# A cosine product that reads its queries from PSUM, biases in three bf16 parts, and fewer small vector steps in a top-k attention

## The chip, the cores and the metric

The kernel runs on one core of a Trainium2 chip. The core has TensorE (matrix products, written to PSUM), VectorE, ScalarE and GpSimd (elementwise work; GpSimd reads and writes SBUF only), and SyncE, which issues transfers between the chip's HBM and the core's SBUF. The engines run at the same time and meet by semaphores. The metric is the device time of one execution in microseconds (us).

## What is computed

A small language model tower: token embedding, a top-k attention layer, a mixture of experts, a cosine attention layer, and a block-sparse feed-forward layer, on 8 rows of 512 tokens with 256 features each.

```python
h = tok(x)                                     # U * s @ Vt, gathered
h = h + attn(layernorm(h))                     # 16 heads of 16; of 512 scores a row the 153 largest are kept, then softmax
h = h + ffn(layernorm(h))                      # 8 experts, 2 a token, and a shared one
h = h + cos_attn(layernorm(h))                 # below
h = h + blocks(layernorm(h))                   # 16 blocks of 64, 4 a token

def cos_attn(query):                           # query: [L=8, N=512, E=256]
    qn = _ln(query, g1, b1)
    q = relu(_phm(qn, qA, qS, qb))             # _phm(x, A, S, b) = x @ W(A, S) + b, W is 256 x 256
    k = relu(_phm(query, kA, kS, kb))
    v = _phm(query, vA, vS, vb)
    # per position n and head of 16 features, over the 8 rows l:
    # weight(l, l') = (q_l . k_l') * cos(angle_l - angle_l'),  out_l = sum weight * v_l' / max(sum weight, 1e-6)
    out = _ln(attn + qn, g2, b2)
    return _phm(out, oA, oS, ob) + out
```

The attention of `cos_attn` runs over the first axis, so that each of the 512 positions attends among its own 8 rows.

## The kernel before

The program is a row of stages with a barrier between two of them: embedding, the projections of the top-k attention (`qkv`), the attention itself (`attend`), its output projection, the router and the experts (`moe`), the cosine attention (`cos_attention`) and the feed-forward layer (`tail`). Each engine's program is written out by hand, in the order in which it runs; nothing is scheduled by a planner.

**`attend`.** 128 pairs of a row of the batch and a head are worked off two by two, in 64 slots. A slot is four tiles of 128 queries by 512 keys for each of the two. TensorE writes the scores to PSUM (L551); VectorE copies them to SBUF and takes the largest (L795); ScalarE counts by sign and sum how many scores of a row lie above a threshold (L687), three times, and VectorE moves the threshold by small instructions on [128, 8] (L800 to L932, L972 to L1021). With the last threshold VectorE masks a tile and finds in `need` how many too many are kept (L788). TensorE recomputes the scores with the mask pushed down (L579). VectorE takes the 8 largest of the rest (L935, L942, L946, L967, L975, L981), limits them to as many as `need` says, and replaces these in the tile (L960, L1001). The limit is a tile `lim` [128, 8 tiles, 8]: L926 compares the rank with `need`, L941 and L958 make of 0 and 1 a very low and a very high number, for tiles 0 to 3 and 4 to 7, and L956 and L993 take the minimum with `best`. `Steps` is a helper for VectorE: `did` counts a semaphore up when an instruction is done, `after` waits for that count. Some slots call `rare_rows`, which repeats a round in place. TensorE, ScalarE and VectorE work on three slots at the same time; TensorE turns the replaced tiles (L597) and ScalarE takes exponents (L694).

**`moe`.** Eight units of the shared expert, 39 groups of 256 tokens, eight shared units. For a group SyncE fetches the rows, TensorE transposes them, VectorE takes them over (`take_turned`, L1525 to L1527, for group k only once the rows of group k−4 are back in HBM), TensorE makes two products (L1345, L1358), VectorE scales the result (`keep_group`, L1539), and GpSimd sends it to HBM by two indirect transfers (L1408). Ahead of them GpSimd fetches the weights of group k+4 (L1392). Behind groups 5, 11, 17 and 23 GpSimd does one part of the weights of the cosine attention (`build_phm`, L1197 and L1202). SyncE loads the biases of these weights early in the stage, one row each.

**`cos_attention`.** The 32 tiles n are numbered by sequence tile `it` (0 to 3) and row l (0 to 7). TensorE makes a projection as two f32 products of 256 columns (L1607) and an f32 product of the bias row with ones (L1608). Queries and keys of a tile have one semaphore, ScalarE moves both to SBUF through a ReLU (L1643), and those of the next sequence tile are made ahead, one tile for each of the loop's steps. The values of a sequence tile are made at its start, 8 projections (L1652 copies them). VectorE's `score(it, k, l)` multiplies the queries of row l with the keys of all 8 rows (L1679, 2048 elements a partition, both inputs in SBUF), sums by head (L1682), applies the cosines and divides (L1685 to L1693). GpSimd multiplies the weights with the values (L1667, the tile `cos_mix`), TensorE sums the 8 products (L1631), and `collect` adds the sum to the row (L1700), two steps later.

## Time and profile before

| | |
|---|---|
| time, median of 3 runs | 3605.45 us (3598.81 to 3635.01) |
| the profiled execution, its own time | 3610.61 us |
| its span, first to last instruction | 3608.8 us |
| mean granted clock of TensorE | 0.835 of full |
| busy: TensorE, VectorE, ScalarE, GpSimd | 76%, 68%, 48%, 13% of the span |

Busy time by stage, in us:

| stage | stretch | TensorE | VectorE | ScalarE | GpSimd | granted clock |
|---|---|---|---|---|---|---|
| `attend` | 424 to 2165 | 1323 | 1599 | 1411 | 63 | 0.82 |
| experts' groups | 2440 to 2717 | 274 | 64 | 62 | 136 | 1.00 |
| norms ahead of the cosine loop | 2797 to 2858 | 33 | 53 | 20 | 0 | 0.53 |
| cosine loop | 2858 to 3226 | 306 | 284 | 33 | 125 | 0.89 |
| `tail` | 3226 to 3608 | 339 | 166 | 74 | 0 | 0.92 |

A busy time is the sum of the durations of an engine's instructions. An instruction that waits inside itself for something that another engine holds counts as busy. The rows below name instructions by their line, their operation and the tiles that they write and read ("out<-in"), with partitions x elements.

### The profile page before, as it was taken

Reading aid. Unit: us, or ns where it says so; the run is one execution under the profiler, and the core shown is the slowest. Engines: PE = TensorE matmul, PEld = TensorE weight load, DVE = VectorE, ACT = ScalarE, POOL = GpSimd, SP = SyncE. Lnnn points to the kernel's source line nnn. Section 1 sums busy time; section 2 is a strip of 40 time slices with the busy share of each in tenths; the row PEclk is TensorE's granted clock in tenths of the full one; section 3 lists DMA queues with packets and bytes.
Section 4 is the critical chain, followed back from the end, with each engine's and each line's share of the span. In section 5 each row is a group of like instructions: output and inputs, shape, how many; then the busy total and the mean of one; then the engine's idle time right before and its main releaser. Section 6 shows DMA issues by size and latency. Waiting matters only on the chain. (4 is left out here: it accounts for less than half of the span.)

```text
span 3608.8 us, 50847 instructions
## 1 busy us (share of the span) xinstructions
PE 2757.4 (76%) x12839; PEld 1626.6 (45%) x12976; DVE 2447.3 (68%) x8231; ACT 1724.0 (48%) x4295; POOL 472.6 (13%) x630
## 2 busy tenths in 40 slices
PE   4177567787787787777777785689999688857999
PEld 2155323333333333333333333568887466545565
DVE  1144499898999899899999995412224688885342
ACT  1122388788887888777888870112222211001221
POOL 3011100000000000000000000163641033320000
PEclk9777688787878879788887987579999699877999
DMA  5822301010110110110110003135663000000000
GB/s 100 143 88 88 107 18 30 20 33 21 29 33 17 34 33 23 28 33 17 33 33 17 22 10 105 38 139 168 209 213 109 1 1 1 1 27 1 18 12 18
DMA packets 130561, 187.01 MB, mean 52 GB/s; under 512 B 22633, under 2 KB 98872, under 8 KB 125129
## 3 DMA queue, kind: packets, MB, share of 16 engines
q1 hardware_dynamic: 116793, 125.13, 12.7%
q0 software_dynamic: 13456, 58.89, 4.9%
q14 instruction: 259, 2.12, 0.2%
q8 instruction: 53, 0.87, 0.1%
HBM read 126.91 MB, written 68.32 MB: 54 GB/s over the span
## 5 line engine op out<-in xcount | busy, mean ns | idle before, releaser
L687 ACT ACTIVATE sgn<-X,nthr 128x512 bf16<-128x512 f32 x1024 | 722.9, 707 | 110.8 <-DVE nthr L886 109.0
L551 PE MATMUL psS_at<-k_ring,q_ring 128*128 (+1 forms) x959 | 427.2, 497 | 226.0 <-DVE Z L1001 115.1
L551 PEld LDWEIGHTS psS_at<-k_ring,q_ring 128*128 (+1 forms) x1024 | 105.9, 108 | 649.9 <-issue 558.1
L694 ACT ACTIVATE PT<-psT_at 128x512 f32<-128x512 f32 x512 | 291.0, 590 | 217.3 <-PE psT_at L603 210.6
L795 DVE TENSOR_SCALAR_CACHE_REDUCE X<-psS_at 128x512 f32<-128x512 f32 x512 | 336.8, 687 | 49.2 <-PE psS_at L551 36.8
L687 ACT ACTIVATE sgn<-X,thr 128x512 bf16<-128x512 f32 x512 | 363.0, 712 | 13.8 <-DVE X L795 12.3
L788 DVE TENSOR_SCALAR_CACHE_REDUCE M<-X,thr 128x512 bf16<-128x512 f32 x512 | 360.1, 742 | 0.0
L579 PE MATMUL psS_at<-M,push 128*128 128x512 bf16 x512 | 232.1, 453 | 140.1 <-DVE Z L960 139.8
L597 PE MATMUL psT_at<-turn,Z 128*128 128x128 bf16 x2048 | 251.4, 259 | 38.9 <-ACT PT L694 19.2
L597 PEld LDWEIGHTS psT_at<-turn,Z 128*128 128x128 bf16 x2048 | 194.2, 119 | 174.0 <-issue 96.6
L600 PE MATMUL psT_at<-maxT,pick 24*128 24x128 bf16 x2048 | 241.0, 249 | 0.0
L615 PE MATMUL psO_at<-PT,v_now 128*32 128x512 f32 x1024 | 235.9, 602 | 0.2
L748 POOL TENSOR_TENSOR low<-floor,top 128x8 f32<-128x8 f32 x64 | 13.0, 203 | 1595.2 <-DVE X L795 1595.2
L603 PE MATMUL psT_at<-q_ring,k_ring 128*128 (+1 forms) x448 | 206.0, 460 | 0.0
L1631 PE MATMUL psSum_cos<-cos_mix,ident 128*128 128x256 f32 x512 | 149.3, 456 | 60.0 <-POOL cos_mix L1667 60.0
L687 ACT ACTIVATION_READ_ACCUMULATOR sgn<-X,nthr 128x1 f32 x1024 | 191.1, 187 | 0.0
L1001 DVE MATCH_REPLACE8 Z<-best,psS_at 128x512 bf16<-128x512 f32 x256 | 174.1, 680 | 0.0
L1385 ACT ACTIVATE hidden<-psH_moe,ring_w 128x256 f32<-128x256 f32 x156 | 65.5, 471 | 224.1 <-PE psH_moe L1345 224.1
L1667 POOL TENSOR_TENSOR cos_mix<-cos_v,cos_a 128x2048 f32<-128x2048 f32 x32 | 125.5, 3922 | 352.5 <-DVE cos_a L1693 288.3
L960 DVE MATCH_REPLACE8 Z<-best,psS_at 128x512 bf16<-128x512 f32 x256 | 171.3, 681 | 0.0
L600 PEld LDWEIGHTS psT_at<-maxT,pick 24*128 24x128 bf16 x2048 | 136.2, 105 | 72.6 <-issue 41.1
L1679 DVE TENSOR_TENSOR cos_prod<-cos_q,cos_k 128x2048 f32<-128x2048 f32 x32 | 135.2, 4224 | 34.5 <-ACT cos_k L1643 32.4
(354 smaller groups left out, 5043.7 us busy)
## 6 DMA issues: line engine op xcount, KB each, us to landing
q_ring<-q_parts SPq DMA_DIRECT2D x256, 64.0 KB, 2.4
k_ring<-k_parts SPq DMA_DIRECT2D x256, 64.0 KB, 2.3
moe_in<-empty_row SPq DMA_DIRECT2D x1, 10062.0 KB
group_rows<-moe_in SPq DMA_DIRECT2D x39, 258.0 KB, 5.2
v_rows<-v_stage SPq DMA_DIRECT2D x8, 1024.0 KB, 4.3
v_now<-v_rows SPq DMA_DIRECT2D x32, 256.0 KB, 3.7
moe_rows<-moe_out SPq DMA_DIRECT2D x8, 1024.0 KB, 8.0
q_parts<-parts SPq DMA_DIRECT2D x16, 384.0 KB, 2.6
```

The lines of the kernel that those rows point to most:

```text
L551: return nc.tensor.matmul(psS[:, i, :], flat(ring[0][:, bass.ds(r, 1), i * P:(i + 1) * P]), flat(ring[1][:, bass.ds(r, 1), :]), start=True ...
L579: nc.tensor.matmul(psS[:, i, :], push[:], M[:, ST * u + i, :], start=False, stop=True).then_inc(s["pushed"], 1)
L597: nc.tensor.matmul(out[:, i * P:(i + 1) * P], Z[:, u, i, j * P:(j + 1) * P], turn[:], start=(i == 0), stop=False, skip_group_check=True)
L600: nc.tensor.matmul(out[:, i * P:(i + 1) * P], pick[LO:LO + PARTS, ST * u + i, :], maxT[LO:LO + PARTS, par, :], start=False, stop=False, sk ...
L603: nc.tensor.matmul(out, flat(ring[1][:, bass.ds(r, 1), j * P:(j + 1) * P]), flat(ring[0][:, bass.ds(r, 1), :]), start=False, stop=True, sk ...
L615: mm = nc.tensor.matmul(psO[at:at + 2 * HD, :], v_now[:, 2 * par + u, j, :], PT[:, u, j, :], start=(j == 0), stop=(j == ST - 1), skip_grou ...
L687: nc.scalar.activation(sgn[:, 1 if which else 0, ST * u + i, :], X[:, held, ST * u + i, :], ACT.Sign, bias=bias, accum_out=cnt[:, which, S ...
L694: nc.scalar.activation(PT[:, u, j, :], psT[:, j % 2, :], ACT.Exp).then_inc(s["exped"], 1)
L788: nc.vector.tensor_scalar(M[:, at, :], X[:, held, at, :], thr[:, at:at + 1], float(KEEP), ALU.is_gt, ALU.subtract, accum_out=need[:, at:at ...
L795: nc.vector.tensor_scalar(X[:, held, at, :], psS[:, i, :], 1.0, None, ALU.mult, ALU.max, accum_out=top[:, par, at:at + 1]).then_inc(s["cop ...
L960: nc.vector.match_replace(Z[:, 0, i, :], best[:, i, :], psS[:, i, :], -BIG).then_inc(s["replaced"], 1)
L1001: nc.vector.match_replace(Z[:, 1, i, :], best[:, ST + i, :], psS[:, i, :], -BIG).then_inc(s["replaced"], 1)
```

## The change

Three parts.

1. **Cosine attention.** Queries stay in PSUM. They have their own two banks `psQ` and their own semaphore `asked`; keys have `psK`. The product is a scalar-tensor-tensor that takes the maximum with zero and multiplies, reads the queries from PSUM, and counts `multiplied`. Queries are made two steps ahead instead of eight; ScalarE moves only keys and values. 
2. **Biases.** Each bias of queries, keys and values is split on GpSimd, once, into three bf16 parts whose sum is the f32 value; the bias product is one bf16 product of [3, 128] ones with [3, 256] parts. The split stands in `moe` behind group 24.
3. **Attention.** The square of a distance and the product of two distances are one instruction, with a broadcast input. The limit is `need * 2 BIG − (rank + 0.5) * 2 BIG`, one fused instruction for four tiles, and the minimum is fused with a maximum with −BIG. A slot has 46 counted steps instead of 49.

```diff
-                    st.did("q1", nc.vector.tensor_tensor(sq_d[:], dist[:, 1, :], dist[:, 1, :], ALU.mult))
                     st.did("e", nc.vector.tensor_tensor(gap[:], dist[:, 0, :], dist[:, 1, :], ALU.subtract))
-                    st.did("pr", nc.vector.tensor_tensor(wish[:], dist[:, 0, :], dist[:, 1, :], ALU.mult))
+                    st.did("pr", nc.vector.tensor_tensor(signs[:], dist[:, 0:2, :], dist[:, 1:2, :].to_broadcast((P, 2, NT)), ALU.mult))
...
-                    st.did("below", nc.vector.tensor_tensor(lim[:], ranks, needs8, ALU.is_lt))
+                    st.did("below", nc.vector.scalar_tensor_tensor(lim[:, 0:ST, :], needs8[:, 0:ST, :], 2 * BIG, ranks[:, 0:ST, :], ALU.mult, ALU.subtract))
...
                     v.wait_ge(s["over"], START + h + 1)
+                    v.wait_ge(s["pushed"], tile(h, 0, 3))
...
-                    st.after("below")
-                    v.wait_ge(s["pushed"], tile(h, 0, 3))
-                    st.did("lim0", nc.vector.tensor_scalar(lim[:, 0:ST, :], lim[:, 0:ST, :], 2 * BIG, -BIG, ALU.mult, ALU.add))
...
-                    st.did("chosen0", nc.vector.tensor_tensor(best[:, 0:ST, :], best[:, 0:ST, :], lim[:, 0:ST, :], ALU.min))
+                    st.did("chosen0", nc.vector.scalar_tensor_tensor(best[:, 0:ST, :], lim[:, 0:ST, :], -BIG, best[:, 0:ST, :], ALU.max, ALU.min))
                     st.after("chosen0")
-                    st.did("lim1", nc.vector.tensor_scalar(lim[:, ST:NT, :], lim[:, ST:NT, :], 2 * BIG, -BIG, ALU.mult, ALU.add))
+                    st.did("below1", nc.vector.scalar_tensor_tensor(lim[:, ST:NT, :], needs8[:, ST:NT, :], 2 * BIG, ranks[:, ST:NT, :], ALU.mult, ALU.subtract))
...
+def split_phm_bias(nc, pool, m, prod, part):
+    whole = m.phm_bias[:, 0:3, :].rearrange("p x d -> p (x d)")
+    out = m.bias_parts[:].rearrange("p x d -> p (x d)")
+    left = prod[0:3, 0:2, :].rearrange("p x e -> p (x e)")[:, 0:3 * D]
+    nc.gpsimd.memset(m.ones3[:], 1.0)
+    src = whole
+    for j in range(3):
+        nc.gpsimd.tensor_copy(part[:, j, :], src)
+        pool.drain()
+        if j < 2:
+            nc.gpsimd.tensor_tensor(left, src, part[:, j, :], ALU.subtract)
+            pool.drain()
+            src = left
+    for j in range(3):
+        nc.gpsimd.tensor_scalar(part[:, j, :] if j else out, part[:, j, :], m.ident[0:3, j:j + 1], None, ALU.mult)
+    pool.drain()
+    for j in range(1, 3):
+        nc.gpsimd.tensor_tensor(out, out, part[:, j, :], ALU.add)
+        pool.drain()
...
+                if k == 6 * PHM:
+                    split_phm_bias(nc, pool, m, phm_prod, bias_part)
...
-                    return nc.tensor.matmul(out, m.ones[0:1, :], bias[:, x, :], start=False, stop=True)
+                    return nc.tensor.matmul(out, m.ones3[:], m.bias_parts[:, x, :], start=False, stop=True)
...
+                def keys(n):
+                    if n >= 2:
+                        pe.wait_ge(s["kept"], START + n - 1)
+                    projection(1, psK[:, n % 2, 0:D], m.xT, n).then_inc(s["made"], 1)
+
+                def queries(n):
+                    if n >= 2:
+                        pe.wait_ge(s["multiplied"], START + n - 1)
+                    projection(0, psQ[:, n % 2, 0:D], qnT, n).then_inc(s["asked"], 1)
...
                 for n in range(BATCH):
-                    queries_keys(n)
+                    keys(n)
+                queries(0)
+                queries(1)
...
                         if it < SEQ_TILES - 1:
-                            queries_keys(n + BATCH)
+                            keys(n + BATCH)
+                        if n + 2 < TILES:
+                            queries(n + 2)
...
-                    nc.vector.tensor_tensor(prod[:], Q[:, l:l + 1, :].to_broadcast((P, BATCH, D)), K[:, k, :, :], ALU.mult)
+                    v.wait_ge(s["asked"], START + it * BATCH + (l + 1))
+                    nc.vector.scalar_tensor_tensor(prod[:], psQ[:, l % 2:l % 2 + 1, 0:D].to_broadcast((P, BATCH, D)), 0.0, K[:, k, :, :],
+                                                   ALU.max, ALU.mult).then_inc(s["multiplied"], 1)
```

The second square and product of distances (L972 and L973), the second half's minimum (L993) and the limits in `rare_rows` are changed in the same way.

Three places of the engines' programs. VectorE's program of a slot of the attention, from the threshold's step to the copy of a distance, before (`lim` is the limit, `best` the 8 largest, `flags` and `code` tell of rare rows):

```order
L919 TENSOR_TENSOR upd_moves<-upd_far,step 128x8
L922 TENSOR_TENSOR upd_gap<-upd_gap,upd_slope 128x8 [waits attend_small]
L926 TENSOR_TENSOR lim<-rank,need 128x64 [waits attend_pushed,attend_small]
L930 COPY_PREDICATED upd_moves<-upd_flips,upd_gap 128x8
L932 TENSOR_TENSOR nthr<-nthr,upd_moves 128x8 [waits attend_small]
L935 MAX best<-psS_at 128x8 x2
L937 SCALAR_TENSOR_TENSOR flags<-psX_at,flag_weights 1x24 [waits attend_over]
L941 TENSOR_SCALAR lim<-lim 128x32 [waits attend_pushed,attend_small]
L942 MAX best<-psS_at 128x8
L945 TENSOR_REDUCE code<-flags 1x1 [waits attend_over_read]
L946 MAX best<-psS_at 128x8
L949 COPY upd_partner<-dist 128x8 [waits attend_small]
```

The same place in the changed kernel:

```order
L918 TENSOR_TENSOR upd_moves<-upd_far,step 128x8
L921 TENSOR_TENSOR upd_gap<-upd_gap,upd_slope 128x8 [waits attend_small]
L925 SCALAR_TENSOR_TENSOR lim<-need,steep_ranks 128x32 [waits attend_pushed,attend_small]
L929 COPY_PREDICATED upd_moves<-upd_flips,upd_gap 128x8
L931 TENSOR_TENSOR nthr<-nthr,upd_moves 128x8 [waits attend_small]
L934 MAX best<-psS_at 128x8 x2
L937 SCALAR_TENSOR_TENSOR flags<-psX_at,flag_weights 1x24 [waits attend_pushed,attend_over]
L939 MAX best<-psS_at 128x8
L942 TENSOR_REDUCE code<-flags 1x1 [waits attend_over_read]
L943 MAX best<-psS_at 128x8
L946 COPY upd_partner<-dist 128x8 [waits attend_small]
```

The limit is half as wide, the instruction that rescaled it is gone, and its wait for `pushed` stands one instruction earlier. Later in the slot the square of a distance (L973) is dropped in the same way as L898: both products are one instruction on 128x16.

TensorE in the cosine loop, behind the first sequence tile's value projections, up to the first sum and a little beyond, before:

```order
L1607 MATMUL psQK_cos<-W_phm,qnT 128x256 [waits cos_kept]
L1607 MATMUL psQK_cos<-W_phm,qnT 128x256
L1608 MATMUL psQK_cos<-phm_bias,ones 128x256
L1607 MATMUL psQK_cos<-W_phm,xT 128x256 x2
L1608 MATMUL psQK_cos<-phm_bias,ones 128x256
L1631 MATMUL psSum_cos<-cos_mix,ident 128x256 [waits cos_mixed]
L1631 MATMUL psSum_cos<-cos_mix,ident 128x256 x7
L1607 MATMUL psQK_cos<-W_phm,qnT 128x256 [waits cos_kept]
L1607 MATMUL psQK_cos<-W_phm,qnT 128x256
```

The same place in the changed kernel:

```order
L1630 MATMUL psK_cos<-W_phm,xT 128x256 [waits cos_kept]
L1630 MATMUL psK_cos<-W_phm,xT 128x256
L1631 MATMUL psK_cos<-phm_bias_parts,ones 128x256
L1630 MATMUL psQ_cos<-W_phm,qnT 128x256 [waits cos_multiplied]
L1630 MATMUL psQ_cos<-W_phm,qnT 128x256
L1631 MATMUL psQ_cos<-phm_bias_parts,ones 128x256
L1662 MATMUL psSum_cos<-cos_mix,ident 128x256 [waits cos_mixed]
L1662 MATMUL psSum_cos<-cos_mix,ident 128x256 x7
```

The key's projection comes first, the query's is for the tile two steps ahead and waits for a product of VectorE; the bias pass has other inputs.

GpSimd's queue in the experts, behind the sends of group 24, before:

```order
L1392 DMA ring_w<-w_rows,expert_row 128x2052 [waits moe_made]
L1408 DMA moe_out<-group_out,goes 8192x256 [waits moe_y_kept]
L1408 DMA moe_out<-group_out,goes 8192x256
L1392 DMA ring_w<-w_rows,expert_row 128x2052 [waits moe_made]
L1408 DMA moe_out<-group_out,goes 8192x256 [waits moe_y_kept]
```

The same place in the changed kernel, from the second send of group 24:

```order
L1428 DMA moe_out<-group_out,goes 8192x256
L1208 MEMSET ones 3x128
L1211 CAST bias_part<-phm_bias 3x768
L1214 TENSOR_TENSOR phm_prod<-phm_bias,bias_part 3x768
L1211 CAST bias_part<-phm_prod 3x768
L1214 TENSOR_TENSOR phm_prod<-phm_prod,bias_part 3x768
L1211 CAST bias_part<-phm_prod 3x768
L1218 ISA
L1218 TENSOR_SCALAR phm_bias_parts<-bias_part,ident 3x768
L1218 TENSOR_SCALAR bias_part<-bias_part,ident 3x768 x2
L1221 TENSOR_TENSOR phm_bias_parts<-phm_bias_parts,bias_part 3x768 x2
L1412 DMA ring_w<-w_rows,expert_row 128x2052 [waits moe_made]
```

The split stands ahead of the fetch of weights for group 29 and the sends of group 25.

## Rows read from the trace of the kernel before

**Rows 1.** stretches: start:end, us, busy PE PEld DVE ACT POOL, PEclk, DMA share, GB/s

```profile
1000.00:1100.00 100.00, 76.73 (x411) 32.66 (x416) 91.36 (x374) 84.05 (x220) 3.96 (x20) 0.82 0.11 30
...
2886.00:3228.00 342.00, 278.43 (x992) 195.19 (x990) 285.14 (x296) 28.06 (x82) 125.48 (x32) 0.88 0.00 1
```

**Rows 2.** groups by form, attention's VectorE: line, tiles, shapes, busy us, mean ns, idle

```profile
L795 DVE TENSOR_SCALAR_CACHE_REDUCE X<-psS_at 128x512 f32<-128x512 f32 x512 | 336.8, 687 | 49.2 <-PE psS_at L551 36.8 <-DVE thr L1021 7.4 <-issue 3.0
...
L926 DVE TENSOR_TENSOR lim<-rank,need 128x64 f32<-128x64 f32 x64 | 14.4, 224 | 2.9
```

**Rows 3.** timeline, VectorE, a slot of the attention: start us, us, what

```profile
1250.24 0.17 DVE L898 TENSOR_TENSOR upd_sq<-dist 128x8 f32<-128x8 f32 x1
1250.32 0.16 DVE L899 TENSOR_TENSOR upd_gap<-dist 128x8 f32<-128x8 f32 x1
...
1252.23 0.22 DVE L926 TENSOR_TENSOR lim<-rank,need 128x64 f32<-128x64 f32 x1
1252.37 0.16 DVE L930 COPY_PREDICATED upd_moves<-upd_flips,upd_gap 128x8 f32<-128x8 int32 x1
```

**Rows 4.** timeline, GpSimd around group 24 of the experts

```profile
2636.35 4.94 POOL L1202 TENSOR_TENSOR W_phm<-W_phm,phm_prod 128x512 f32<-128x512 f32 x4 [1.61 <-issue]
...
2646.05 1.00 POOL L1392 DMA_INDIRECT ring_w<-w_rows,expert_row  x1 [0.30 <-issue]
...
2648.67 0.99 POOL L1408 DMA_INDIRECT moe_out<-group_out,goes  x1 [0.30 <-issue]
```

**Rows 5.** timeline, expert groups 28 and 29: VectorE's take, then TensorE

```profile
2652.45 0.17 DVE L1525 CAST goes<-group_rows 128x2 int32<-128x2 f32 x1 [2.02 <-DMA moe_out<-group_out,goes]
...
2656.90 3.62 PE L1345 MATMUL psH_moe<-group_xT,ring_w 128*128 128x256 f32 x16
```

**Rows 6.** groups by form, GpSimd: line, tiles, shapes, busy us, mean ns, idle

```profile
L1667 POOL TENSOR_TENSOR cos_mix<-cos_v,cos_a 128x2048 f32<-128x2048 f32 x32 | 125.5, 3922 | 352.5 <-DVE cos_a L1693 288.3 <-ACT cos_v L1652 55.8 <-PE psSum_cos L1631 8.4
...
L1202 POOL TENSOR_TENSOR W_phm<-W_phm,phm_prod 128x512 f32<-128x512 f32 x12 | 14.8, 1267 | 4.9 <-issue 4.9
...
L750 POOL CAST max_parts<-low 128x8 bf16<-128x8 f32 x64 | 12.2, 191 | 8.4
```

**Rows 7.** timeline, VectorE and GpSimd in the cosine loop

```profile
2941.62 5.33 DVE L1679 TENSOR_TENSOR cos_prod<-cos_q,cos_k 128x2048 f32<-128x2048 f32 x1
...
2951.21 3.68 POOL L1667 TENSOR_TENSOR cos_mix<-cos_v,cos_a 128x2048 f32<-128x2048 f32 x1 [6.41 <-DVE cos_a L1693]
2951.39 0.40 DVE L1700 TENSOR_TENSOR query<-query,psSum_cos 128x256 f32 x1
2951.71 5.33 DVE L1679 TENSOR_TENSOR cos_prod<-cos_q,cos_k 128x2048 f32<-128x2048 f32 x1
```

**Rows 8.** timeline, VectorE and GpSimd, first and later sequence tiles

```profile
2886.33 2.29 DVE L1679 TENSOR_TENSOR cos_prod<-cos_q,cos_k 128x2048 f32<-128x2048 f32 x1 [32.35 <-ACT cos_k L1643]
...
2973.14 2.27 DVE L1679 TENSOR_TENSOR cos_prod<-cos_q,cos_k 128x2048 f32<-128x2048 f32 x1
...
2985.32 3.68 POOL L1667 TENSOR_TENSOR cos_mix<-cos_v,cos_a 128x2048 f32<-128x2048 f32 x1 [20.34 <-ACT cos_v L1652]
...
2985.65 3.50 DVE L1693 TENSOR_TENSOR cos_a<-cos_a,cos_den 128x128 f32<-128x128 f32 x1
...
3224.61 0.42 DVE L1700 TENSOR_TENSOR query<-query,psSum_cos 128x256 f32 x1 [8.85 <-PE psSum_cos L1631]
```

**Rows 9.** timeline, TensorE: first projection, its bias, the next; a sum of eight

```profile
2858.60 1.10 PE L1607 MATMUL psQK_cos<-W_phm,qnT 128*128 128x256 f32 x4 [0.93 <-PEq L207]
...
2859.63 0.69 PE L1608 MATMUL psQK_cos<-phm_bias,ones 1*128 1x256 f32 x2
...
2860.26 1.13 PE L1607 MATMUL psQK_cos<-W_phm,xT 128*128 128x256 f32 x4
...
2965.03 6.35 PE L1631 MATMUL psSum_cos<-cos_mix,ident 128*128 128x256 f32 x16 [3.19 <-POOL cos_mix L1667]
...
3002.70 3.72 PE L1631 MATMUL psSum_cos<-cos_mix,ident 128*128 128x256 f32 x16
```

More of the change, by code:

```diff
@@ L52 @@
          'active', 'made', 'y_free', 'y_kept', 'back0', 'back1', 'back2', 'back3', 'summed'],
- 'cos': ['v_made', 'v_kept', 'sum_made', 'loaded', 'built', 'made', 'kept', 'scored', 'mixed', 'summed', 'norm'],
+ 'cos': ['v_made', 'v_kept', 'sum_made', 'loaded', 'built', 'made', 'kept', 'scored', 'mixed', 'summed', 'multiplied', 'asked', 'norm'],
  'tail': ['small', 'w_loaded', 'normed', 'turned', 'moved', 'projected', 'added_out', 'vars', 'root', 'centred', 'logits', 'read',
@@ L479, in attend @@
         far_d = sb("upd_far", [P, NT])
+        signs = sb("upd_signs", [P, 2, NT])
         mv = sb("upd_moves", [P, 3, NT])
@@ L812, in round_in_place @@
                     at = ST * u + i
-                    nc.vector.tensor_tensor(best[:, at, :], best[:, at, :], lim[:, at, :], ALU.min)
+                    nc.vector.scalar_tensor_tensor(best[:, at, :], lim[:, at, :], -BIG, best[:, at, :], ALU.max, ALU.min)
                 v.drain()
@@ L1704, in _ @@
                         it = pair * 2 + k
[L1705 removed]
+                        v.wait_ge(s["kept"], START + BATCH * (it + 1))
                         for l in range(BATCH):
```

53 lines of the change are left out of this document (25 added, 28 removed).

## Prediction

> **What bounds the kernel now.** I read the busy line in 40 slices first, then the busy time by stretches, then each stretch from its own timeline. The kernel is a row of stages with a barrier between them, so a saving counts only where its own stage is bound. Three stages are touched: the top-k attention (424 to 2165 us), the experts (2440 to 2717 us) and the cosine loop (2858 to 3226 us).
>
> In the attention VectorE is busy 91 of 100 us, TensorE 77 and ScalarE 84 [rows 1]. VectorE's queue is the bound: in a slot (two heads; 64 of them in 1741 us, 27 each) its instructions start one behind the other. It does wait at some slots' start for TensorE's scores, 36.8 us in all over 512 tiles [rows 2].
>
> In the cosine loop VectorE is busy 285 of 342 us [rows 1], but part of that is no work. The product L1679 takes 2.29 us with GpSimd idle [rows 8], and 5.33 us in the steady loop, where GpSimd's `mix` (3.68 us) has started 0.5 us earlier: it ends at 2954.89, and 2.29 us later is 2957.2, just where the product ends (2951.71 + 5.33) [rows 7]. So the product first waits for GpSimd. L1693, 128 elements from two SBUF tiles, shows the same lock: 3.50 us behind a `mix` [rows 8]. L1700, with one input in PSUM and one in SBUF, starts during the same `mix` and takes 0.40 us [rows 7]. A step of the loop is 10.09 us (2941.62 to 2951.71) [rows 7].
>
> In the experts TensorE is busy without a gap (274 of 277 us by the table). GpSimd sends each group's rows off and is also given side work.
>
> **The change part by part.**
>
> *Cosine product.* It now reads the queries from PSUM, as L1700 reads its second input. A step loses 5.33 − 2.29 = 3.04 us, to 7.05 us. The form (scalar-tensor-tensor, 2048 elements, first input in PSUM) is not in the trace. Bounds: 2.29 us as the plain product of the same size [rows 8]; 5.33 us if the SBUF input still goes through what GpSimd holds [rows 7]. I take 2.29, because L1700 is nearest in its kinds of input. The Trainium skill (SBUF — State Buffer, "Who interferes with whom") says that a VectorE instruction with at most one SBUF input, outside the two-port modes, does not contend with GpSimd; by that rule the stage gains the 89 us below, without it 25. L1700's row agrees.
>
> *Projections.* A projection takes 1.66 us, 0.63 of it the f32 bias pass [rows 9]. In bf16 it is one record in place of two. Bounds: 0 and 0.63 (nothing gained). I take 0.25, a half of the two records' price and a little less: a projection is 1.28 us.
>
> *Prologue.* Before, 16 projections precede the first product: 2858.60 to 2886.33, 27.7 us [rows 8, 9]. Now it is 8 keys and one query: 9 × 1.28 + 0.45 for ScalarE = 12.0 us. Gain 15.7.
>
> *First sequence tile*, from its first product. The values are kept at 9 more projections = 11.6 us, so the first `mix` runs 11.6 to 15.3. The second score's L1693 (due at 12.6) waits for it, as at 2985.65, and ends at 15.6. A score alone is a step less the row work between scores (0.32 for L1700 [rows 7], as much for its moments), 6.41. So 6.41 (third score), 0.33 + 6.41 (fourth), four steps of 7.05: the last score ends at 57.0. Then `mix` 3.8, the sum 3.7 [rows 9], VectorE's close of the tile 1.8: 66.3 us. Before it was 2973.14 − 2886.33 = 86.8 [rows 8]. Gain 20.5.
>
> *Later tiles.* Before, (3224.61 − 2973.14) / 3 = 83.8 each [rows 8]. The values were late: the first `mix` began 12.2 us after the first product (2985.32 − 2973.14) [rows 8]; eight shorter projections bring it to 9.0. It then holds up the second score by 1.4 us instead of 3.2. Sum: 14.2 (two scores), 6.41, 0.33 + 6.41, 4 × 7.05, 9.3 for the close = 64.9. The last has 1.7 us of its close behind 3224.61: 63.2. Gains 18.9, 18.9, 20.6. All: 15.7 + 20.5 + 58.4 = 94.6. The last sum of a tile may start after idle time of TensorE; the first tile's took 6.35 us so, not 3.72 [rows 9]. Four such cost 10.6, so the bound below is 84. I take 89.
>
> Cover: TensorE's step is two projections and a sum, 2 × 1.28 + 3.7 = 6.3 us, under VectorE's 7.05. With a bias pass of 0.63 it is 7.0: just level, the prologue and values are later by 3 to 4 us each, and the stage gains about 78. The new wait is the product's for `asked`. Query n+2 is issued behind sum n−1, which ends 7.5 us after score n−1; with a key ahead of it, it is there about 10 us after that score, and is wanted after 14.8. Query n+2's own wait, `multiplied` for product n, has long been met. Behind it in TensorE's queue stands sum n, which VectorE wants only after score n+2. ScalarE loses 32 copies that nothing waits for once the prologue is over.
>
> *Small steps of the attention.* Per slot: L898 and L973 go; each costs 0.08 us from start to start [rows 3], as their busy time overlaps the next instruction's. L941 (0.08) goes. L926, 64 wide, 0.14 us to the next start [rows 3], becomes 32 wide: about 0.10. L958 is replaced by one of its width, the min by a max-min of its width: nothing. Sum 0.28 us × 64 = 18 us. Bounds: 0.20 (if the wider product of signs and the two fused forms cost a little more), of which the waits on TensorE could absorb a third: 9 us; above, 0.35 with the rare rounds' shorter limits: 22 us. Three of the four steps stand ahead of the replacements for which TensorE waits, so TensorE comes earlier too. I take 16.
>
> *GpSimd's split of the biases.* New: a memset, 3 casts, 2 subtractions, 3 scalings, 2 additions, all 768 wide and with drains, behind group 24's two sends, where GpSimd is already late from the build behind group 23. It next fetches at 2646.05 and sends group 25 until 2649.7 [rows 4]; the send lands, and VectorE takes group 29 at 2652.45 and is done by 2653.3; TensorE wants that at 2656.90 [rows 5]. So 3.6 us are covered; the rest stalls TensorE, the bound. Price: two-input 768 wide, between 3.68 × 768/2048 = 1.4 us and 1.267 × 1.5 = 1.9 [rows 6, 7]: four at 1.7 = 6.8. The one-input six lie between 0.19 [rows 6] and the same 1.9; I take 1.0 = 6.0. Drains, nine, from nothing to the 1.61 seen once in a build [rows 4], at 0.2: 1.8. Together 14.6, bounds 8 and 28. Stall: 14.6 − 3.6 = 11 us, bounds 4 and 24. The skill (GPSIMD Engine Reference, 4.1 Engine selection) has one-input work near line rate and two-input work about twice slower than VectorE; by that the six cost about 5 and the sum is 10. No row here shows it.
>
> **Sum.** −89 − 16 + 11 = −94. Against the profiled execution, 3610.6 us (span 3608.8): 3516.6. The median of the runs shown is 3605.45, 0.14% below it: 3511.
>
> **The rivals.**
> A. *The product still waits for GpSimd* (the SBUF input is now the second one; in L1700 it is the first). Then the steps stay at 10.09, and only prologue and values gain: 15.7 + 3 × 3 = 25. −25 − 16 + 11 = −30: 3575. Against it stands L1700; for it, that no row has this order of inputs beside a running `mix`.
> B. *The split costs its upper bound and the attention absorbs its part*: −84 − 9 + 24 = −69, 3536. For it: GpSimd has not yet run a scaling of this kind, and a first use may cost more than its work.
> C. *TensorE becomes the bound at its lower clock; slower.* At 1.2 GHz sum and projections double: 12.6 us a step against 10.09 now. Over 28 steps +68, the later values' 24 projections 24 × (2.56 − 1.66) = +22, prologue 9 × 2.56 − 27.7 = −5, with −16 and +11: +80, 3686. It decides once about six tenths of the loop run at the lower clock (94 us to lose, 5.5 a step lost to the forecast's 7.05). Against it: the granted clock is 0.88 of full in the loop [rows 1] at 7 us of work in 10; now it is 6.3 in 7.05, so less idle.
> D. *Nothing from the attention, half from the loop* (an unseen wait for a query each step, about 1.5 us): −45 + 11: 3572.
>
> **How the numbers follow.** Forecast 0.70, B 0.13, A 0.09, D 0.05, C 0.03. The likeliest alone spans 3492 (−95, −22, +4) to 3530 (−84, −9, +18); to hold 8 in 10 the range takes in B and stops short of A: 3492 to 3545. About 1%, 36 us, is what a measurement of this kernel tells from none. Faster by over 1%: forecast, B and a little of A: 0.88. Within 1%: most of A, D: 0.09. Slower: 0.03.
>
> **What would show it.** L1679's successor at 2.3 us throughout, GpSimd's `mix` at 3.7 and never 5.7, steps of 7.0 us; first product 12 us behind the first projection; bias pass 0.25 us; a slot of the attention 0.25 us shorter; one gap of some 11 us in TensorE behind group 28, none elsewhere in the experts. Wrong if: the product is bimodal again, VectorE waits for psQ, TensorE's clock falls in the loop, or the slots stay as long with more wait on TensorE's scores.

## The result, and the profile after

| | before | after |
|---|---|---|
| median of the runs | 3604.7 us (3598.81 to 3635.01, 4 runs) | 3495.33 us (3490.25 to 3496.91, 4 runs) |
| the profiled execution, span | 3610.61, 3608.8 | 3496.91, 3495.1 |
| mean granted clock of TensorE | 0.835 | 0.844 |

The ratio is 0.9672, 95% interval 0.9617 to 0.9727: 118 us, where 94 were forecast. The ratio stands for means, and one of the four executions before took 3635 us; the medians differ by 109 and the two profiled executions by 113.7 us. 3495 lies in the range of 3492 to 3545, but 0.9672 × 3605.45 = 3487 lies below it. Without the one long execution the ratio of the means is 0.970, which gives 3497, just inside. Either way the gain was 15 to 24 us larger than the sum.

The span, cut at instructions that both kernels have (us; the attention from the first to the last minimum of tiles 0 to 3, the experts from the first to the last scaling of a group):

| stretch | before | after | difference | forecast |
|---|---|---|---|---|
| start to the first copy of scores | 424.4 | 421.4 | −3.0 | 0 |
| first copy to first minimum | 41.5 | 41.6 | 0 | 0 |
| attention | 1690.5 | 1657.0 | −33.5 | −16 |
| to the experts | 298.4 | 295.9 | −2.5 | 0 |
| experts | 281.8 | 299.9 | +18.1 | +11 |
| last scaling to the first cosine product | 149.7 | 133.5 | −16.2 | −15.7 |
| first to last product | 318.7 | 245.2 | −73.5 | with the next row −73 |
| from the last product on | 403.8 | 400.6 | −3.2 | |

From the profile's page of the changed kernel, the costliest groups (columns as in [rows 2], both shapes together for L1365):

```profile
L797 DVE TENSOR_SCALAR_CACHE_REDUCE X<-psS_at 128x512 f32<-128x512 f32 x512 | 336.6, 686 | 44.6 <-PE psS_at L553 33.6
...
L1365 PE MATMUL psH_moe<-group_xT,ring_w 128*128 128x256 f32 x624 | 143.9, 384 | 18.2 <-issue 18.2
L1697 POOL TENSOR_TENSOR cos_mix<-cos_v,cos_a 128x2048 f32<-128x2048 f32 x32 | 117.8, 3682 | 267.4 <-ACT cos_v L1682 170.9
L1662 PE MATMUL psSum_cos<-cos_mix,ident 128*128 128x256 f32 x512 | 125.7, 401 | 31.5 <-POOL cos_mix L1697 31.5
```

GpSimd's mix (L1697) takes 3682 ns in the mean and 3.69 us at most, where [rows 6] has 3922: none of the 32 is held up by a product any more. TensorE now stands idle for 18.2 us ahead of L1365, 15.2 of them in one gap; before, the longest such gap in the experts was 1.3 us. By form, in the stretch 2700 to 3300:

```profile
L1710 DVE SCALAR_TENSOR_TENSOR cos_prod<-psQ_cos,cos_k 128x2048 f32<-128x2048 f32 x32 | 73.0, 2283 | 18.4 <-PE psQ_cos L1631 16.1 <-issue 2.3
...
L1631 PE MATMUL psK_cos<-phm_bias_parts,ones 3*128 3x256 bf16 x32 | 8.9, 278 | 0.0
```

The product L1710 takes 2283 ns in the mean and 2.29 at most, all 32 of them. Before, 12 of the 32 (the first three of each sequence tile) took 2.3 us and the other 20 took 5.33 to 5.66, 4224 in the mean [rows 7, 8]. The step, from the timeline of GpSimd and VectorE (start, duration):

```profile
2878.51 3.68 POOL L1697 TENSOR_TENSOR cos_mix<-cos_v,cos_a 128x2048 f32<-128x2048 f32 x1 [2.97 <-DVE cos_a L1725]
...
2878.69 0.41 DVE L1732 TENSOR_TENSOR query<-query,psSum_cos 128x256 f32 x1
2879.01 2.28 DVE L1710 SCALAR_TENSOR_TENSOR cos_prod<-psQ_cos,cos_k 128x2048 f32<-128x2048 f32 x1
...
2885.99 2.28 DVE L1710 SCALAR_TENSOR_TENSOR cos_prod<-psQ_cos,cos_k 128x2048 f32<-128x2048 f32 x1
```

Answering to [rows 7]: the product at 2879.01 starts 0.5 us after a mix that runs until 2882.19, and still ends at 2881.29. The next starts 6.98 us later, 10.09 before. Beginning and end of the cosine attention, TensorE and VectorE, answering to [rows 8, 9]:

```profile
2837.73 1.10 PE L1630 MATMUL psK_cos<-W_phm,xT 128*128 128x256 f32 x4 [0.93 <-PEq L207]
2838.77 0.28 PE L1631 MATMUL psK_cos<-phm_bias_parts,ones 3*128 3x256 bf16 x1
...
2849.25 2.29 DVE L1710 SCALAR_TENSOR_TENSOR cos_prod<-psQ_cos,cos_k 128x2048 f32<-128x2048 f32 x1 [16.12 <-PE psQ_cos L1631]
...
3110.58 0.42 DVE L1732 TENSOR_TENSOR query<-query,psSum_cos 128x256 f32 x1 [8.39 <-PE psSum_cos L1662]
```

2837.73 to 2849.25 is 11.5 us for nine projections, where sixteen took 27.7. A bias pass is one record of 0.28 us, 0.20 to the next start.

The split of the biases on GpSimd, and what VectorE (L1547, group 29) and TensorE do at that time, answering to [rows 4, 5]:

```profile
2605.96 0.99 POOL L1428 DMA_INDIRECT moe_out<-group_out,goes  x1 [0.30 <-issue]
2606.93 0.19 POOL L1208 MEMSET ones<- 3x128 bf16 x1
2607.08 0.81 POOL L1211 CAST bias_part<-phm_bias 3x768 bf16<-3x768 f32 x1
2610.11 1.63 POOL L1214 TENSOR_TENSOR phm_prod<-phm_bias,bias_part 3x768 f32<-3x768 f32 x1 [2.22 <-issue]
...
2615.68 2.20 POOL L1218 TENSOR_SCALAR phm_bias_parts<-bias_part,ident 3x768 bf16<-3x768 bf16 x1 [0.24 <-issue]
2617.88 4.37 POOL L1218 TENSOR_SCALAR bias_part<-bias_part,ident 3x768 bf16<-3x768 bf16 x2
2622.40 3.38 POOL L1221 TENSOR_TENSOR phm_bias_parts<-phm_bias_parts,bias_part 3x768 bf16<-3x768 bf16 x2
2626.58 1.05 POOL L1412 DMA_INDIRECT ring_w<-w_rows,expert_row  x1 [0.80 <-issue]
2627.93 1.02 POOL L1428 DMA_INDIRECT moe_out<-group_out,goes  x1 [0.30 <-issue]
2629.26 0.99 POOL L1428 DMA_INDIRECT moe_out<-group_out,goes  x1 [0.30 <-issue]
...
2632.67 0.17 DVE L1547 CAST goes<-group_rows 128x2 int32<-128x2 f32 x1 [20.90 <-DMA moe_out<-group_out,goes]
...
2617.82 0.60 PE L1349 MATMUL psX_moe<-ident,group_rows 128*128 128x128 f32 x4
2633.64 6.07 PE L1365 MATMUL psH_moe<-group_xT,ring_w 128*128 128x256 f32 x16 [15.22 <-issue]
```

The split begins at 2606.9 and GpSimd comes back to the transfers at 2626.58, 19.6 us later. The sends of group 25 are out at 2630.3, VectorE takes group 29 at 2632.67, and TensorE, done with the transposes of 2617.82, starts its next product at 2633.64 after 15.2 us of idleness. That product then takes 6.07 us; the same one before took 3.62 [rows 5]. The windows of the gap and of the 7 us behind it (columns as in [rows 1]) show why:

```profile
2620.00:2633.60 13.60, 0.00 (x0) 0.00 (x0) 0.83 (x3) 0.00 (x0) 10.98 (x10) 0.55 0.33 101
2633.60:2640.50 6.90, 6.86 (x21) 5.63 (x22) 1.71 (x5) 1.59 (x4) 3.52 (x4) 0.65 0.97 356
```

The granted clock was 0.55 of full while TensorE stood still, and 0.65 in the stretch behind, busy 6.86 of 6.90 us: mostly 1.2 GHz, not 2.4.

VectorE's first and last minimum of tiles 0 to 3 in the attention, after:

```profile
463.00 0.19 DVE L953 SCALAR_TENSOR_TENSOR best<-lim,best 128x32 f32<-128x32 f32 x1 [0.97 <-DVE upd_partner L946]
...
2119.96 0.19 DVE L953 SCALAR_TENSOR_TENSOR best<-lim,best 128x32 f32<-128x32 f32 x1 [0.42 <-DVE best L943]
```

and before:

```profile
465.89 0.19 DVE L956 TENSOR_TENSOR best<-best,lim 128x32 f32<-128x32 f32 x1 [0.60 <-DVE upd_partner L949]
...
2156.34 0.19 DVE L956 TENSOR_TENSOR best<-best,lim 128x32 f32<-128x32 f32 x1 [0.73 <-DVE best L946]
```

1656.96 against 1690.45 us. This stretch repeats: in the seven traces with the changed attention (this one, and those of kernels below that leave it as it is) it lies between 1652.0 and 1658.2 us. The instructions whose removal was priced make up about half of the difference; the experiments below look for the other half.

### The profile page after: what moved, and what is told of

Read it like the earlier page. It is cut to its first block and busy times, and to the rows that moved or that the text cites. A ratio compares the mean times of both kernels' runs of the same rounds, so it can differ in the third digit from the quotient of the medians.

```text
span 3495.1 us, 50391 instructions
## 1 busy us (share of the span) xinstructions
PE 2681.6 (77%) x12743; PEld 1587.1 (45%) x12880; DVE 2360.5 (68%) x8033; ACT 1713.2 (49%) x4263; POOL 478.9 (14%) x641
## 5 line engine op out<-in xcount | busy, mean ns | idle before, releaser
L581 PE MATMUL psS_at<-M,push 128*128 128x512 bf16 x512 | 218.6, 427 | 129.5 <-DVE Z L957 129.3
L750 POOL TENSOR_TENSOR low<-floor,top 128x8 f32<-128x8 f32 x64 | 12.9, 202 | 1562.1 <-DVE X L797 1562.1
L602 PEld LDWEIGHTS psT_at<-maxT,pick 24*128 24x128 bf16 x2048 | 134.9, 104 | 71.8 <-issue 39.5
L1365 PE MATMUL psH_moe<-group_xT,ring_w 128*128 128x256 f32 x624 | 143.9, 384 | 18.2 <-issue 18.2
L1697 POOL TENSOR_TENSOR cos_mix<-cos_v,cos_a 128x2048 f32<-128x2048 f32 x32 | 117.8, 3682 | 267.4 <-ACT cos_v L1682 170.9
L1662 PE MATMUL psSum_cos<-cos_mix,ident 128*128 128x256 f32 x512 | 125.7, 401 | 31.5 <-POOL cos_mix L1697 31.5
```

Of the source, the lines that this page charges most:

```text
L581: nc.tensor.matmul(psS[:, i, :], push[:], M[:, ST * u + i, :], start=False, stop=True).then_inc(s["pushed"], 1)
L602: nc.tensor.matmul(out[:, i * P:(i + 1) * P], pick[LO:LO + PARTS, ST * u + i, :], maxT[LO:LO + PARTS, par, :], start=False, stop=False, sk ...
```

## The experiments

Twelve kernels ran, on three chips, each beside the kernel before on its chip (medians there 3620, 3606 and 3600 us). So ratios and stretches of the traces are compared, not times across chips.

**Parts alone.** The first kernel has the attention's edits and nothing else.

> The kernel before with the attention's part of the change alone. In the two traces the last limit's minimum of the attention stands 33.4 us closer to its first one, against 16 to 18 us forecast. Theory P (the small steps really bring twice the time of the instructions left out): 3604.7 - 33 - 2 = about 3570, and in its profile the attention from the first to the last minimum takes 1657 us. Theory Q (half of those 33 us is chance of the two profiled executions, since the granted clock in the attention's first quarter was 0.79 in one and 0.81 in the other): -17 us, about 3588, 1673 us.

Ratio 0.9906 (0.9871 to 0.9941), 34 us, and 1652.0 us between first and last minimum. Theory P holds, Q is out.

The second has everything but the attention's edits.

> The change without its attention part: cosine product, projections, biases and their split. By the two traces the cosine attention gains 16 us ahead of its first product and 77 behind it, and the experts lose 18: -75 us, about 3530. If the parts add, this gain and that of the attention alone sum to the whole one, 118 us by the ratio. Rival: the gain of the attention alone is 17 and the missing 16 us come from somewhere behind it (norms, tail); then this kernel gains about 90 and stands at 3515.

Ratio 0.9786 (0.9748 to 0.9825), 77 us. Its attention takes 1692.2 us, the experts 302.3, the cosine stretches 133.7 and 245.9: the parts add, 34 + 77 = 111 us against 109 to 118 for both. The missing gain lies in the attention.

**The split.** It is moved behind the last group:

```diff
-                if k == 6 * PHM:
+                if k == GROUPS - 1:
                     split_phm_bias(nc, pool, m, phm_prod, bias_part)
```

> The changed kernel with the split of the biases moved from behind group 24 to behind the last group's sends, where eight shared units (about 50 us of TensorE work) follow that GpSimd has nothing to do with. Theory of the stall (GpSimd's 19.6 us hold up group 25's sends, 3.6 us are covered, and TensorE, once idle, does the next product at half its clock): the experts are 18 us shorter and the time is 3495 - 18 = 3477. Rival, the bf16 biases are worth no split in any place, since the parts have to be ready before the cosine attention and GpSimd then ends last in the stage: no gain, 3495. Rival, only the forecast's 11 us come back: 3484.

Ratio 0.9639 (0.9600 to 0.9678). The experts take 282.3 us instead of 299.9: 17.6 us back, as the theory of the stall had it; no stretch behind them is longer by more than 0.4 us. GpSimd's first and last group of the split, and VectorE's start of the norms:

```profile
2711.21 0.20 POOL L1208 MEMSET ones<- 3x128 bf16 x1
...
2729.75 4.95 POOL L1221 TENSOR_TENSOR phm_bias_parts<-phm_bias_parts,bias_part 3x768 bf16<-3x768 bf16 x2 [0.15 <-issue]
...
2768.32 0.21 DVE L184 TENSOR_TENSOR ln_mean_query<-moments 128x32 f32<-128x32 f32 x1 [0.30 <-PEq L1239]
```

The split ends near 2735, 33 us before anything waits for GpSimd. By the ratios it is worth 12 us against the changed kernel's first measurement and 20 against its second (below), or 17 and 20 if the long executions of the kernel before are left out of the means; the intervals overlap, and the sure evidence is the stage.

**The bias pass.** The f32 bias product of one row returns, and the split goes:

```diff
-                    return nc.tensor.matmul(out, m.ones3[:], m.bias_parts[:, x, :], start=False, stop=True)
+                    return nc.tensor.matmul(out, m.ones[0:1, :], bias[0:1, x, :], start=False, stop=True)
```

> The changed kernel with the f32 bias product of one row and without the split. The forecast had the bias pass at 0.63 instead of 0.25 us and TensorE's step of the cosine loop at 7.0 us, level with VectorE's, and the stage 11 us longer; the split's 18 us in the experts are gone. So -18 + 11 = -7, 3488. If the split in its place costs only the 11 us of the forecast, both kernels are level at 3495. If TensorE becomes the bound of the loop, because the sum waits for a projection, the stage is longer by 32 x 0.76 = 24 and the time is 3501.

Ratio 0.9724 (0.9676 to 0.9773), 3514.9 us against 3494.1 of the kernel with the split last, on the same chip and the same experts (282.6 and 282.3 us). The two differ in the bias pass alone: 3.8 us ahead of the first product and 18.3 behind it. By form:

```profile
L1708 DVE SCALAR_TENSOR_TENSOR cos_prod<-psQ_cos,cos_k 128x2048 f32<-128x2048 f32 x32 | 73.1, 2285 | 30.3 <-PE psQ_cos L1629 27.8 <-issue 2.5
...
L1629 PE MATMUL psK_cos<-phm_bias,ones 1*128 1x256 f32 x64 | 22.2, 426 | 0.0
```

Two records of 426 ns stand in place of one of 278. VectorE's product keeps its 2.29 us and the steps in the middle of a tile their 7.0, so it is neither: a sequence tile takes 72.8 and 71.8 us instead of 66.4 and 67.1, mostly at its start, where the values and the first mix stand in a row. The forecast had 11 us for both stretches and measured are 22. In its first place the split cost 17.6 of these 22; the bf16 biases pay well only when it is moved.

**The lock.** Queries go through ScalarE to two small tiles in SBUF:

```diff
+                def keep_queries(n):
+                    act.wait_ge(s["asked"], START + n + 1)
+                    nc.scalar.activation(Q[:, n % 2, :], psQ[:, n % 2, 0:D], ACT.Relu).then_inc(s["q_kept"], 1)
...
-                    v.wait_ge(s["asked"], START + it * BATCH + (l + 1))
-                    nc.vector.scalar_tensor_tensor(prod[:], psQ[:, l % 2:l % 2 + 1, 0:D].to_broadcast((P, BATCH, D)), 0.0, K[:, k, :, :],
+                    v.wait_ge(s["q_kept"], START + it * BATCH + (l + 1))
+                    nc.vector.scalar_tensor_tensor(prod[:], Q[:, l % 2:l % 2 + 1, :].to_broadcast((P, BATCH, D)), 0.0, K[:, k, :, :],
```

> The changed kernel with the queries copied from PSUM to two small tiles of SBUF by ScalarE, through its ReLU, and read from there by the same fused product; all orders of projections stay. Theory of the lock: with both inputs in SBUF the product waits for GpSimd's mix again, 5.3 to 5.7 us in the steady loop instead of 2.28, and the steps go from 6.98 to about 10; 28 such steps give +85 us, about 3580. Rival (the fused form, or the new order of projections, freed the product): products stay at 2.3 and the time at 3495 to 3500.

Ratio 0.9890 (0.9832 to 0.9949), 3568.8 us. By form:

```profile
L1719 DVE SCALAR_TENSOR_TENSOR cos_prod<-cos_q,cos_k 128x2048 f32<-128x2048 f32 x32 | 135.0, 4219 | 19.1 <-ACT cos_q L1678 16.8 <-issue 2.3
L1706 POOL TENSOR_TENSOR cos_mix<-cos_v,cos_a 128x2048 f32<-128x2048 f32 x32 | 127.5, 3985 | 330.4 <-ACT cos_v L1689 174.2 <-DVE cos_a L1734 156.2
```

The same fused instruction in the same order of projections takes 4219 ns in the mean and up to 5.66 us when its queries lie in SBUF, and the stretch of products is 314.5 us instead of 245.2 (318.7 before). So where the queries lie is worth about 69 us, 62 of them in the products' own durations (32 × 1.94). The expectation had 85, because it counted 28 slow products; there are 20, as before. The Trainium skill (SBUF — State Buffer, "Who interferes with whom") says that a VectorE instruction with two SBUF inputs contends with a GpSimd instruction that reads SBUF; these rows agree, 4219 against 2283 ns.

**Halves of the attention's change.** Signs alone, on the kernel before:

> The kernel before with the products of distances alone merged (two instructions fewer a slot, a wait for each less). By the instructions left out: 2 x 0.08 x 64 = 10 us, 0.28%; if a small step is worth twice its own time wherever it stands: 20 us, 0.6%, and the attention between its first and last minimum takes 1671 us instead of 1691.

Limits alone, on the kernel before:

> The kernel before with the change of the limits alone (one instruction fewer, one half as wide, shorter rare rounds). By the instructions: 0.12 x 64 + 2 = 10 us less; twice that if a small step is worth twice its own time: 17 to 20, 1672 us between first and last minimum. If most of the unexpected 16 us come from the limits (their rescaling stood ahead of the replacements, behind a wait for TensorE), this kernel gains 25 and the signs alone 8.

The ratios say little (0.9969, 0.9918 to 1.002; 0.9949, 0.9908 to 0.999), since ten of their twenty executions took some 35 us longer than the rest; the profiled one of the limits is among them, and its long cosine prologue is told of at the end. The medians of the other executions are 25 us (signs) and 23 us (limits) below that of the kernel before. The attention itself is clear in the traces: 1669.9 us for the signs (−21), 1666.6 for the limits (−24). Each brings twice its own instructions, and together they bring 34, less than their sum. No price for one instruction gives that.

**Fillers.** Three instructions of the same forms are put back at the same places of the changed kernel:

```diff
+                    nc.vector.tensor_tensor(pad8[:, 0, :], dist[:, 1, :], dist[:, 1, :], ALU.mult)
...
+                    nc.vector.tensor_scalar(pad32[:], ranks[:, 0:ST, :], 2 * BIG, -BIG, ALU.mult, ALU.add)
...
+                    nc.vector.tensor_tensor(pad8[:, 1, :], dist[:, 2, :], dist[:, 2, :], ALU.mult)
```

> The changed kernel with three small instructions of VectorE put back at the places of the three that the change took away, of the same forms and sizes; they write two tiles of their own that nothing reads, and count and wait for no semaphore. Theory S (VectorE's own time is what counts, and other engines' waits follow it): the attention gets back most of its 33 us, 1685 us or more between first and last minimum, and the time is about 3525. Theory T (the waits on semaphores of the instructions left out were worth the other half): only 15 us come back, 1672 us, 3510.

Ratio 0.9723 (0.9665 to 0.978), 3510.3 us; the attention takes 1674.6 us. About 18 us come back, not 33. So the executed work is worth about what the forecast gave it (18 us, start to start), and theory T was right that the rest is something else. Its guess at what, the semaphores, was not tested by this kernel; the next two show another cause.

**Code that is never executed.** The two branches for very rare rows, which no slot of this input enters, get more instructions; what is executed stays the same:

```diff
                         nc.vector.memset(need[:, tiles], float(KEEP))
+                        for _ in range(14):
+                            nc.vector.memset(need[:, tiles], float(KEEP))
```

> The changed kernel with 28 small instructions a slot put into the two branches of the rare rounds that no slot of this input enters (14 in each): they are part of the program and are never executed. In the traces of all kernels with either half of the attention's change, even the one with three fillers, VectorE's waits between the first and the last limit are 12 to 16 us shorter than before, and the wait behind the read of the register for the rare rows is 0.48 us in about a third of the slots, where before it is 0.79 in nearly all. The built program of a slot has 324 instructions for VectorE before, 296 in the changed kernel. Theory L (the second half of the attention's gain comes from where the skipped code lies, not from work): with 324 again the 0.48 us waits are gone, the attention takes about 1672 us between first and last minimum instead of 1656, and the time is about 3510. Theory W (the waits follow from VectorE's executed steps and their semaphores): nothing changes, 1656 and 3495.

Ratio 0.9721 (0.9655 to 0.9788), 3505.9 us, 10.7 more than the changed kernel beside it. First and last minimum:

```profile
461.36 0.19 DVE L955 SCALAR_TENSOR_TENSOR best<-lim,best 128x32 f32<-128x32 f32 x1 [0.95 <-DVE upd_partner L948]
...
2128.44 0.19 DVE L955 SCALAR_TENSOR_TENSOR best<-lim,best 128x32 f32<-128x32 f32 x1 [0.44 <-DVE best L945]
```

1667.1 us, where the changed kernel on this chip had 1655.2. The same in the kernel before, with two instructions more in each branch:

> The kernel before with 4 instructions a slot more in the same branches that are never entered (2 in each; 328 instead of 324 in a slot). Nothing executed is different. Theory L: the waits change, since the code of each slot is displaced against the one before it; the 0.48 us waits appear in a part of the slots, and the attention is some 10 to 15 us shorter, about 1677 us instead of 1691. Theory W: 1691 us, as before.

Ratio 0.9956 (0.9929 to 0.9983): a kernel with four instructions a slot added is faster, by 12 us in the medians (3587.8 against 3600.0). First and last minimum:

```profile
458.33 0.19 DVE L958 TENSOR_TENSOR best<-best,lim 128x32 f32<-128x32 f32 x1 [0.60 <-DVE upd_partner L951]
...
2133.00 0.19 DVE L958 TENSOR_TENSOR best<-best,lim 128x32 f32<-128x32 f32 x1 [0.73 <-DVE best L948]
```

1674.7 us instead of 1690.5. Of its waits (us in total, times, longest):

```profile
DVE best L958 <- DVE upd_partner L951: 41.1, 58, 0.8
```

and the same of the kernel before:

```profile
DVE best L956 <- DVE upd_partner L949: 45.4, 58, 0.9
```

This is the wait behind the read of a register that decides on the rare rows. It has mostly two sizes, near 0.48 and near 0.79 us. All kernels beside each other, worked out from VectorE's timeline between first and last minimum. Idle is the sum of the times in which no instruction of VectorE runs. The last column counts the register waits under 0.6 us, in the 58 slots whose copy of a distance (`upd_partner`) stands just ahead of the minimum. The counts of built instructions come from the built programs, not from the traces.

| kernel | small steps executed, against before | VectorE's instructions in a slot of the loop, as built | attention, us | idle, us | short register waits, of 58 |
|---|---|---|---|---|---|
| before | 0 | 324 | 1690.5 | 129.6 | 0 |
| all but the attention's edits | 0 | 324 | 1692.2 | 130.7 | 0 |
| signs alone | −2 | 322 | 1669.9 | 118.5 | 10 |
| limits alone | −1 | 298 | 1666.6 | 114.6 | 19 |
| changed, three fillers | 0 | 299 | 1674.6 | 116.0 | 19 |
| changed | −3 | 296 | 1657.0 | 114.2 | 15 |
| changed, once more | −3 | 296 | 1655.2 | 112.7 | 15 |
| the attention's edits alone | −3 | 296 | 1652.0 | 108.5 | 15 |
| changed, 28 skipped | −3 | 324 | 1667.1 | 124.6 | 1 |
| before, 4 skipped | 0 | 328 | 1674.7 | 115.5 | 11 |

Theory L holds from both sides. With 324 instructions a slot, whether executed or not, the short waits all but vanish and VectorE has 10 to 14 us more idle time than in the same kernel with another count. The change shortened a slot by 28 built instructions, 24 of them in the rare branches, and so left the bad count. The time in which VectorE does run, attention less idle, is 1560.9 us before and 1542.8 after, 18 us less; the rest of the 33.5 is idle time.

A second wait tells of the place of the code. The loop goes back to its start three times in this stretch. Such a turn in the kernel before:

```profile
1506.66 0.69 DVE L795 TENSOR_SCALAR_CACHE_REDUCE X<-psS_at 128x512 f32<-128x512 f32 x1 [2.51 <-PE psS_at L551]
...
1509.07 0.69 DVE L795 TENSOR_SCALAR_CACHE_REDUCE X<-psS_at 128x512 f32<-128x512 f32 x1 [1.62 <-PE psS_at L551]
```

and with 4 skipped instructions more:

```profile
1487.63 0.69 DVE L795 TENSOR_SCALAR_CACHE_REDUCE X<-psS_at 128x512 f32<-128x512 f32 x1 [2.48 <-PE psS_at L551]
...
1488.32 0.68 DVE L795 TENSOR_SCALAR_CACHE_REDUCE X<-psS_at 128x512 f32<-128x512 f32 x1
```

All three traces with 324 instructions (before, all but the attention's edits, 28 skipped) have a second wait of 1.4 to 1.6 us at each of the three turns, and the eleven other traces have it at none. The waits at the turns sum to 12.2, 12.5 and 15.8 us in these three, and to 7.5 to 8.1 in the others. From the kernel before to the changed one the turns give 4.4 us and the register waits 6.2, so 10.6 of the 15.4 us of idle time that went are at these two places; where the other 5 come from is not shown.

The Trainium skill (Runtime: NRT & Kernel Launch, "Instruction fetch mechanics") has a mechanism that fits: a taken branch to code outside the part that is at hand has to wait until it is fetched. The traces agree in part. They hold the transfers of kind "instruction", 8 KB each. In the ten kernels of the table, 443 of the 475 long register waits have such a transfer starting 0.3 to 0.9 us behind the start of the minimum, and none of the 105 short ones has. So a long wait goes with a transfer of instructions. The transfer starts when the wait is over, so it is not itself what was waited for, and why 324 is a bad count the runs do not show.

**Side work last.** The four parts of the building of the weights follow the last group too.

> The changed kernel with the split of the biases and also the four parts of the weights' building behind the last group's sends. From the trace with the split alone there: it ended 33 us before the first norm. The four parts take about 8 us each, so GpSimd ends just before the norms or up to 10 us behind them. The experts' groups get 4.5 us shorter (the excesses of 1.9, 1.4, 0.4 and 0.8 us behind groups 8, 14, 20 and 26). Between -22 us against the changed kernel (3473) and -10 (3485), if the barrier then waits for GpSimd.

Ratio 0.9648 (0.9582 to 0.9714), 3481.9 us against 3495.2 beside it. The experts take 278.3 us, 21.6 less, but the way to the first product 146.4 instead of 133.5:

```profile
2756.97 3.38 POOL L1221 TENSOR_TENSOR phm_bias_parts<-phm_bias_parts,bias_part 3x768 bf16<-3x768 bf16 x2
...
2750.49 1.41 DVE L176 BATCH_NORM_STATS2 moments<-resid 128x6 f32<-128x256 f32 x4
2760.75 0.21 DVE L184 TENSOR_TENSOR ln_mean_query<-moments 128x32 f32<-128x32 f32 x1 [8.85 <-PEq L1239]
```

GpSimd ends at 2760.35, and the norms' first instruction follows at 2760.75 after a wait of 8.85 us. The parts in their old places cost 4 us and here 13. Of the versions run, the one with the split alone moved has the lowest ratio; by the stages it is also 9 us better than this one (17.6 against 21.6 − 12.9).

**The changed kernel once more**, on the chip of the last three.

> The changed kernel again, unchanged, beside the other three on one chip: 1656 us in the attention, 3495 us, 0.967 of the kernel before.

Ratio 0.9694 (0.9627 to 0.976), 3495.2 us, attention 1655.2 and experts 299.9 us: these two stages repeat to within 2 us.

## Why the forecast fell short

- *Cosine product*: right. 2.28 us throughout, a step of 6.98 against 7.05; the run with queries in SBUF shows the cause. Rival A, that the product still waits for GpSimd, is out by the same two kernels.
- *Prologue and tiles*: right. 16.2 against 15.7 us; tiles 66.4, 67.1, 63.1 and 64.8 (3045.81 to 3110.58) against 66.3, 64.9, 64.9 and 63.2. All: 93 us, where 94.6 were worked out and 89 taken. The deduction for sums that start late was hardly needed.
- *The cover of the bias pass*, given as 11 us if the pass stayed at 0.63: mis-sized, 22 us. The prediction had the prologue and the values later by 3 to 4 us each, and that adds to more than 11, as there are one prologue and four sets of values. Measured are 3.8 us for the prologue and 6.3, 4.6, 5.2 and 2.2 for the four tiles; the steps in the middle of a tile stayed at 7.0.
- *Small steps of the attention*: the term that was mis-sized most, −16 forecast, −33.5 measured, above its own upper bound of 22. The price of the executed steps, 0.28 us a slot and 18 us in all, was right, as the fillers and the 18 us less of running time show. The failed step is "a slot of the attention 0.25 us shorter": it was 0.52, because the other half is no work. The assumption failed that waits can only absorb a gain: VectorE's idle time fell by 15 us, 10 to 12 of them by where the skipped code lies, as the kernel with 28 skipped instructions shows; the cause of the rest is open.
- *GpSimd's split*: mis-sized, +11 forecast, +18.1 measured, inside its bounds. Its price was 18.9 us instead of 14.6: the casts took 0.81 us as against 1.0, but the three scalings 2.19, more than a subtraction of two f32 inputs (1.63), and 2.2 us passed ahead of the first subtraction. The rate by which the prediction had all six one-input instructions at 5 us fits the casts and not the scalings: the six took 9.0. (Its 10 beside that is the stall, not the price.) The cover of 3.6 us was right (18.9 − 3.6 = 15.3, TensorE idle 15.2). Not in the sum was what the idleness does afterwards: 2.45 us for the next product at the lower clock.
- *Rival B* was half right on the split (24 us, where 18 were measured and 11 forecast) and wrong on the attention; its reason, a dear first use of the scaling, does not hold, as all three scalings took 2.2 us. *D*, half the loop's gain, is out by the step of 6.98; *C*, TensorE's clock as the bound, is out: the loop had a granted clock of 0.97 over 2849.2 to 3112, TensorE busy 229.8 of 262.8 us.

In sum: −33.5 instead of −16, −93 instead of −89, +18 instead of +11, and −5.5 in stretches that the change doesn't touch; −114 instead of −94.

## What to carry to other kernels

A small saving in a stage that branches is to be checked against a kernel that executes the same work and has code added that is never entered: here 3 to 4 per mille were due to where the code lies, and a gain (or a loss) of that size alone does not speak for the edit. Side work for an idle engine belongs where nobody waits for its queue, even if the engine looks idle in the table of busy times; here the same split cost 18 us in one place and nothing in another. If a VectorE instruction beside GpSimd's work has two inputs in SBUF, try reading one of them from PSUM; here it was worth 69 us.

## What the runs showed of the hardware

- Four instructions a slot that are never executed made a kernel 12 us faster (16 in its attention), and 28 made another 11 to 12 us slower.
- GpSimd's scaling with a per-partition scalar, [3, 768] bf16, takes 2.19 us, its cast 0.81 and its sum of two bf16 inputs 1.62. With the split last, beside VectorE's sums of two SBUF tiles, the two sums took 4.95 us together instead of 3.38; that this is the same lock in the other direction is likely, and was not tested.
- About one in five executions of the kernel before (10 of 53) took 30 to 43 us longer. Of all executions of kernels with f32 biases 24 of 101 did so, and none of 36 of kernels with bf16 biases. The profile of the limits alone caught one; the others are known by their times alone. Its norms, and 57 us from its first cosine projection, columns as in [rows 1]:

```profile
2773.00:2830.00 57.00, 30.14 (x125) 21.57 (x123) 49.76 (x108) 18.99 (x33) 0.00 (x0) 0.59 0.00 0
2830.00:2887.00 57.00, 56.94 (x109) 30.32 (x110) 5.32 (x5) 5.74 (x18) 0.00 (x0) 0.50 0.00 1
```

  and the same places in the profile of the signs alone:

```profile
2779.00:2836.00 57.00, 29.21 (x125) 20.90 (x123) 49.77 (x108) 19.02 (x33) 0.00 (x0) 0.59 0.00 0
2836.00:2893.00 57.00, 54.42 (x194) 33.19 (x195) 23.80 (x23) 9.56 (x28) 12.45 (x3) 0.97 0.00 1
```

  In the norms the two are alike: TensorE busy 30.1 and 29.2 of 57 us, 0.59 granted in both. Behind them the first kept half clock (1.2 GHz) though TensorE was busy 56.9 of 57 us, where the second had 0.97 granted and did more work. The first product came 24 us later and the first tile took 98.7 us instead of 87.0. The new order of projections does not prevent it, as two of the six executions with that order and f32 biases took 28 us and more longer. What is left is the bf16 bias pass or its split on GpSimd; how either keeps the clock from staying low is not shown.
